# Both turns of the expert stage by DMA transpose, gated products in deeper rings, down products two pairs behind

### What does this kernel compute?

```python
top_w, top_idx = jax.lax.top_k(weights, 2)
comb = zeros_like(weights).at[arange(N)[:, None], top_idx].add(top_w)
xb = flat.astype(bfloat16)                       # 2048 x 512
ge = einsum('nh,eih->nei', xb, wg)               # 352 wide
ue = einsum('nh,eih->nei', xb, wu)
he = sigmoid(ge) * ue
de = einsum('nei,ehi->neh', he, wd)              # 512 wide
routed = (comb[:, :, None] * de).astype(float32).sum(axis=1)
return x + shared_out + routed
```

### What does the change do?

Both turns become DMA transposes issued by SP, straight from SBUF to SBUF, one for each tile: XS to XT, and HE to HT. PE and ACT no longer take part in them, and banks 6 and 7 of PSUM are free of them. HE has four places instead of two, HT three pairs instead of two. The down product of pair j stands at `tb + j + LAG` with LAG = 2, so between one and two pairs later in PE's list than before; its eviction and its scatter move with it. The four shared-expert products of the stage use bank 6 instead of 4. The gathers keep their places in POOL's list.

```diff
+LAG = 2
...
-        HT = [xf[:, 2048 + 768 * i:2816 + 768 * i].rearrange("p (k n) -> p k n", k=3) for i in range(2)]
-        HE = E[:, 2, 0, 0:384].bitcast(BF).rearrange("p (a n) -> p a n", a=2)
+        h2 = E[:, 2, :, :].rearrange("p k t -> p (k t)").bitcast(BF)
+        HT = [h2[:, 1536 + 768 * i:2304 + 768 * i].rearrange("p (k n) -> p k n", k=3) for i in range(3)]
+        HE = h2[:, 0:1536].rearrange("p (a n) -> p a n", a=4)
...
+        s_xt = [sem(f"xt{i}") for i in range(4)]
+        s_ht = [sem(f"ht{i}") for i in range(6)]
...
-        bank_of = {q: 4 if ndq <= i < ndq + nb else (6, 7, 5, 4)[(i - ndq - nb) % 4] if i >= ndq else 7 if q[0] == "C" else 6 for q, i in dq.items()}
+        bank_of = {q: 6 if ndq <= i < ndq + nb else (6, 7, 5, 4)[(i - ndq - nb) % 4] if i >= ndq else 7 if q[0] == "C" else 6 for q, i in dq.items()}
...
-        te = tb + NP + 3.0
+        te = tb + NP + 3.2
...
-                e.wait_ge(s["de2"], 2 * BETWEEN[dq[q] - ndq] + 1)
+                e.wait_ge(s["de"], listed + dq[q] - ndq)
...
-                if item == last[nb]:
-                    e.wait_ge(s["xte"], NP)
-                elif item == last[nb + 1]:
-                    e.wait_ge(s["hte"], NTILE)
-                elif item in last[nb + 2:nb + 4]:
+                if item in last[nb + 2:nb + 4]:
...
-                    e.wait_ge(s["xt"], j - 3)
+                    for a in range(2):
+                        e.wait_ge(s_xt[2 * (j % 2) + a], 16 * (j // 2 - 1))
...
+        def turn_slots(j, a):
+            q = 2 * j + a
+
+            def f(e):
+                if q == 0:
+                    e.wait_ge(s["xsa"], 16)
+                    e.wait_ge(s["gu"], len(gi))
+                elif q == 1:
+                    e.wait_ge(s_xs[0], 16)
+                else:
+                    e.wait_ge(s_xs[j % 4], 32 * (j // 4) + 16 * min(2, NTILE - 2 * j) - (0 if j % 4 else 16))
+                if q >= 4:
+                    e.wait_ge(s["g2"], q - 3)
+                e.dma_start_transpose(XT[j % 2][:, :, 128 * a:128 * a + 128], XS[j % 4][:, a, :])\
+                    .then_inc(s_xt[2 * (j % 2) + a], 16)
+            sp.at(tb + j - .7 + .2 * a, f)
...
-                if q == 0:
-                    e.wait_ge(s["xte0"], 1)
-                elif q == 1:
-                    e.wait_ge(s["xte"], 1)
+                e.wait_ge(s_xt[2 * (j % 2) + a], 16 * (j // 2 + 1))
...
-                if q >= 2:
-                    e.wait_ge(s["ht"], q - 1)
-                e.scalar_tensor_tensor(HE[:, a, 0:352], TH[:, a, 0:352], 1.0, PS[:, 2 * a + 1, 0:352],
+                if q >= 4:
+                    e.wait_ge(s_ht[(q - 4) % 6], 16 * ((q - 4) // 6 + 1))
+                e.scalar_tensor_tensor(HE[:, q % 4, 0:352], TH[:, a, 0:352], 1.0, PS[:, 2 * a + 1, 0:352],
...
         def turn_hidden(j, a):
             q = 2 * j + a
-            bank = PS[:, 7, :].bitcast(BF)[:, 0:768].rearrange("p (k a n) -> p k a n", k=3, a=2)
-
-            def mm(e):
+
+            def f(e):
                 if q == 0:
                     e.wait_ge(s["hp"], 1)
-                    e.wait_ge(s["de"], listed)
-                else:
-                    e.wait_ge(s["hte"], q)
                 e.wait_ge(s["h2"], q + 1)
-                for k in range(3):
-                    ins = e.transpose(bank[:, k, a, :], HE[:, a, 128 * k:128 * k + 128], identb[:, :])
-                ins.then_inc(s["ht"], 1)
-            pe.at(tb + j + (.9 if a == 0 else 1.1), mm)
-
-            def evac(e):
-                e.wait_ge(s["ht"], q + 1)
-                if q == 0:
-                    e.wait_ge(s["yb"], 4)
-                    e.wait_ge(s["gu"], tuse[3] + 1)
-                if q >= 4:
-                    e.wait_ge(s["d2"], q - 3)
-                e.activation(HT[j % 2][:, :, 128 * a:128 * a + 128], bank[:, :, a, :], ACT.Copy)\
-                    .then_inc(s["hte"], 1)
-            act.at(tb + j + (.98 if a == 0 else 1.18), evac)
+                if q >= 6:
+                    e.wait_ge(s["d2"], q - 5)
+                e.dma_start_transpose(HT[j % 3][:, :, 128 * a:128 * a + 128], HE[:, q % 4, :]).then_inc(s_ht[q % 6], 16)
+            sp.at(tb + j + .4 * a + .4, f)
 
         def down(j, a):
             r = 2 * j + a
 
             def mm(e):
-                e.wait_ge(s["hte"], r + 1)
+                e.wait_ge(s_ht[r % 6], 16 * (r // 6 + 1))
                 if r >= 2:
                     e.wait_ge(s["de2"], r - 1)
-                if a == 0 and j - 1 in BETWEEN:
-                    e.wait_ge(s["de"], listed + BETWEEN.index(j - 1) + 1)
                 for it in range(3):
-                    ins = e.matmul(PS[:, 4 + a, :], HT[j % 2][:, it, 128 * a:128 * a + 128],
+                    ins = e.matmul(PS[:, 4 + a, :], HT[j % 3][:, it, 128 * a:128 * a + 128],
                                    big[:, bass.ds(expert[r] + (2816 + 512 * it), 512)],
                                    start=(it == 0), stop=(it == 2))
                 ins.then_inc(s["d2"], 1)
-            pe.at(tb + j + 1 + (.2 if a == 0 else .65), mm)
+            pe.at(tb + j + LAG + (.35 if a == 0 else .75), mm)
...
-            dve.at(tb + j + 1 + (.38 if a == 0 else .82), evac)
+            dve.at(tb + j + LAG + (.53 if a == 0 else .92), evac)
...
-            pool.at(tb + j + 1 + (.48 if a == 0 else .92), place)
+            pool.at(tb + j + LAG + (.63 if a == 0 else 1.02), place)
```

More of the change, by code:

```diff
@@ L1206, in when @@
                 n = last.index(item)
-                return tb + BETWEEN[n] + 1.7 if n < nb else tb + NP + 2.1 + n * 2.5
+                return tb + BETWEEN[n] + 1.85 if n < nb else tb + NP + 2.1 + n * 2.5
             if item == ("R", 3):
@@ L1590, in shared_down @@
             i = last.index(item)
-            dve.at(tb + BETWEEN[i] + 1.84 if i < nb else sum_at("sum", i), evac)
+            dve.at(tb + BETWEEN[i] + 1.97 if i < nb else sum_at("sum", i), evac)
         def add_base(blk, nt):
@@ L1695, in gather_slots @@
             pool.at(tb + j - 3.1 if j > 1 else when(("G", 3, 0)) + (.9 + .005 * j) * dt_, f)
-        def turn_slots(j):
-            bank, spare = PS[:, 6, :].bitcast(BF), PS[:, 7, :].bitcast(BF)
-            def mm(e):
-                if j == 0:
-                    e.wait_ge(s["de"], listed)
[L1703 to L1718, removed]
-            def evac(e):
[L1721 to L1732, removed]
@@ L1743, in mm @@
                     e.wait_ge(s["h2"], q - 1)
-                if q == 0:
-                    e.wait_ge(s["xte0"], 1)
-                elif q == 1:
-                    e.wait_ge(s["xte"], 1)
+                e.wait_ge(s_xt[2 * (j % 2) + a], 16 * (j // 2 + 1))
                 if a == 0:
-                    if j:
-                        e.wait_ge(s["xte"], j + 1)
                     if j and j % 4 == 0:
@@ L1851, in xattn_moe @@
             gather_slots(j)
-            turn_slots(j)
             for a in range(min(2, NTILE - 2 * j)):
+                turn_slots(j, a)
                 gate_up(j, a)
```

### What did one profiled run look like?

The page is one execution under the profiler, slowest core; times in us unless marked ns, Lnnn a source line. Parts: engine busy times, 40 slices in busy tenths (PEclk is TensorE's granted clock), DMA queues, the critical chain, the costliest instruction groups (busy, mean ns, idle before and its releaser), DMA issues.

```text
span 701.5 us, 12406 instructions
## 1 busy us (share of the span) xinstructions
PE 626.4 (89%) x4018; PEld 263.2 (38%) x4018; DVE 509.5 (73%) x982; ACT 472.8 (67%) x662; POOL 364.0 (52%) x497
## 2 busy tenths in 40 slices
PE   4779989999999999999999988898996798788988
PEld 3623333333333333333332222354443455444522
DVE  2487899999999999999999997544582333333585
ACT  3654999899898998998988889633223554445411
POOL 5466564566575655846752542355248555555400
PEclk9865999999999999999999999999999798999978
DMA  8543245354454446343433411559832222222185
GB/s 296 175 134 100 58 132 154 97 184 118 131 153 139 130 144 171 119 142 104 141 111 95 131 50 46 121 135 219 188 64 83 70 82 68 76 73 72 61 282 205
DMA packets 64989, 88.64 MB, mean 126 GB/s; under 512 B 12624, under 2 KB 45264, under 8 KB 63904
## 3 DMA queue, kind: packets, MB, share of 16 engines
q1 hardware_dynamic: 60032, 68.72, 32.0%
q0 software_dynamic: 4896, 19.14, 11.1%
HBM read 63.75 MB, written 32.74 MB: 138 GB/s over the span
## 4 chain that ended last, share of the span: by engine, by line
PE 64%; DVE 11%; issue 9%; ACT 6%; DMA 4%; POOL 3%; another core or an unknown queue 3%; SPq 1%; ACTq 0%; POOLq 0%; DVEq 0%
PE PS L1075 16%; PE PS L982 11%; PE PS L1047 8%; DVE MX L988 7%; PE PS L1757 5%; PE PS L841 5%; PE PS L1570 4%; PE PS L1298 3%; PE PS L1820 3%; PE PS L836 2%; ACT E L1061 2%; PE PS L1715 1%; PE PS L929 1%; PE PS L1795 1%
## 5 line engine op out<-in xcount | busy, mean ns | idle before, releaser
L988 DVE TENSOR_REDUCE MX<-PS 128x1 f32<-128x512 f32 x512 | 322.3, 684 | 20.2 <-PE PS L982 18.8
L1061 ACT ACTIVATE E<-PS 128x1024 f32<-128x1024 f32 x256 | 253.5, 1020 | 34.0 <-PE PS L1047 29.9
L982 PE MATMUL PS<-BIG 53*128 53x512 f16 x512 | 130.6, 397 | 15.0 <-DVE MX L988 13.5
L1075 PE MATMUL PS<-E,BIG 128*32 128x512 f32 x1024 | 136.9, 606 | 2.0 <-ACT E L1061 2.0
L1047 PE MATMUL PS<-BIG 55*128 55x512 f16 x512 | 102.2, 385 | 8.2 <-ACT E L1061 3.5
L875 POOL TENSOR_TENSOR ML<-BIG,ML 128x512 f32<-128x512 f32 x30 | 38.3, 1275 | 105.3 <-ACT BIG L851 105.3
L982 PEld LDWEIGHTS PS<-BIG 53*128 53x128 f16 x512 | 33.9, 94 | 143.2 <-DVE MX L988 130.0
L1779 DVE SCALAR_TENSOR_TENSOR E<-WP,PS 128x352 bf16<-128x352 f32 x39 | 20.3, 521 | 85.5 <-ACT WP L1769 78.6
L1757 PE MATMUL PS<-BIG,CT 128*128 x312 | 57.6, 331 | 15.9 <-ACT CT L1731 9.5
L851 ACT ACTIVATE BIG<-PS,BIG 128x256 f32<-128x256 f32 x64 | 35.7, 560 | 28.9 <-PE PS L836 17.4
L1047 PEld LDWEIGHTS PS<-BIG 55*128 55x128 f16 x512 | 26.3, 94 | 49.3 <-ACT E L1061 19.4
(11 more groups left out here) (260 smaller groups left out, 944.9 us busy)
## 6 DMA issues: line engine op xcount, KB each, us to landing
scr_parts<-WP SPq DMA_DIRECT2D x96, 128.0 KB
BIG<-scr_parts SPq DMA_DIRECT2D x64, 192.0 KB
BIG<-in_we POOLq DMA_DIRECT2D x8, 1088.0 KB, 13.3
scr_u<-ML SPq DMA_DIRECT2D x32, 256.0 KB, 2.9
X<-in_x SPq DMA_DIRECT2D x8, 512.0 KB, 6.6
CT<-in_ctx SPq DMA_DIRECT2D x8, 512.0 KB, 3.9
ML<-scr_u SPq DMA_DIRECT2D x16, 256.0 KB
ML<-scr_recs SPq DMA_DIRECT2D x16, 256.0 KB
```

What stands on the lines that cost most here:

```text
L982: e.matmul(PS[:, yi[name] % 3, :], QK[rows, qb(u), 0, j0 + jj, 128 * tt:128 * tt + 128], QK[rows, qb(u), 1, j0 + jj, :], start=True, stop= ...
L988: e.tensor_reduce(MX[:, g % 2, c:c + 1], PS[:, yi[name] % 3, :], AX.X, ALU.max)\
L1061: e.activation(E[:, st, 2 * jj:2 * jj + 2, :], PS[:, slot(name):slot(name) + 2, :], ACT.Exp, scale=1 / 1024).then_inc(s["rc"], 1)
L1075: ins = e.matmul(PS[32 * hh:32 * hh + 32, AVB, :], VT[:, b % 2, st, 4 * (g % 4) + hh, :], E[:, st, hh, :], start=(st == 0), stop=(st == 3))
```

### How fast was the old version?

| | before |
|---|---|
| median of 3 runs | 698.57 us (694.91 to 701.50) |
| the profiled execution | 703.33 us, span 701.5 us, mean granted clock 0.948 |
| PE, DVE, ACT, POOL busy over the span | 626.4, 509.5, 472.8, 364.0 us |
| expert stage, first tanh to last scatter issued | 547.1 to 665.3 us |
| 20 us from 600 us: PE, DVE, ACT, POOL busy | 16.1, 6.7, 8.3, 11.7 us |
| DMA engines' mean share in the same 20 us | 0.29, then 0.20 |
| granted clock, 545 to 550, 550 to 560, 580 to 590 us | 0.50, 1.00, 0.66 |

### What was expected?

POOL's unshortened queue of gathers and scatters was taken as the bound: last scatter near 640 us instead of 665, a 25 us ceiling. Other effects taking half left a 12 us gain, 687 us, range 674 to 732.

### Did it help?

Change in run time: +0.75%.

| | before | after |
|---|---|---|
| median of 20 runs | 698.38 us (694.86 to 705.65) | 702.81 us (698.36 to 708.23) |
| ratio after to before, 95% interval | | 1.0075 (1.0053 to 1.0097) |
| the profiled execution | 703.33 us | 704.92 us |
| PE, DVE, ACT, POOL busy | 626.4, 509.5, 472.8, 364.0 us | 614.2, 509.9, 437.1, 364.8 us |
| first gate product begins | 531.34 us | 534.44 us |

The change made the kernel slower by 0.75%. Ratios in this document compare fast runs alone and so can differ from the quotient of the medians beside them; of the ten runs of the kernel with the row turns ahead, further down, three were slow, and its 693.06 us is the median of all ten (691.74 us of the seven fast).

What follows compares the result with a forecast made beforehand.

Steps and rivals of the forecast that it cites:

- the stated range: Whole kernel: 674 to 732 us around the predicted 687 us.
- POOL works through, so its last scatter comes near 640 us: Routed-expert stage: POOL's queue behind the first down product puts its last scatter near 640 us instead of 665.
- The sum: Routed-expert stage: first down product about 10 us in, then 39 scatters and some 27 gathers, 66 x 1.28 = 84 us.
- halved for everything else: Late gathers, tanh and product between gate banks, lower clock and longer drain should take half of the 25 us ceiling.
- Some 25 us of work were to leave PE: Routed-expert stage: turns of hidden products (13.0 us) and of both halves of the gathered rows leave PE.
- POOL's 5.1 us a pair: Routed-expert stage: four gathers or scatters a pair, 0.98 us each plus 0.30 us between, of roughly 5.7 us a pair.
- PE's stalls: Routed-expert stage: PE stalls where gathered rows are late; ACT waited 4.80 us for one pair.
- the first down product: Routed-expert stage: it comes about 10 us after the stage begins, two pairs and a DMA turn.
- The price of a turn: DMA turns: a pair's four move 448 KB, estimated 5.8 us by a plain load of 512 KB in 6.6 us.
- the rival: SP's queue: turns take 7.6 us a pair, gate products wait, 38 us added, 737 us; slower by over 1%: 0.34.
- beside the gathers: DMA turns: all go through one queue, in order, beside the gathers; no size given for that.
- The longer drain: Stage's end: one of four effects that together should take half of the 25 us ceiling; no size of its own.

### Why was the prediction wrong?

The time went the other way. Forecast were 687 us and a gain of 12 us; measured were 702.81 us, 0.75% more than before, inside the stated range.

**The main cause.** It is the order of SP's one list. All 78 turns go through it in order, and the change puts product turns ahead of row turns in it, so that a gated product which is not there yet holds up the rows for the next gate product. The PE time that the DMA turns free (12.4 us less busy between 530 and 665 us) is not gained: gate products wait 22.3 us for row turns, where before they waited 9.5 us for ACT's copies of the rows. With only the row turns moved earlier in that list the kernel took 693.06 us, 0.9867 of before (0.9823 to 0.9912), where the change as made has 1.0075 (1.0053 to 1.0097): 2.1% for the order alone (1.5% by the medians). SP stood 31.2 us at products not yet made, and 10.0 us in the other order (with 15.6 us more at row turns whose place was not free); the gate products waited 22.3 and 9.1 us for their rows.

**What starts many of these waits is open.** ACT's tanh comes between the gate product and the gated product. In the kernel after, eight of 39 tanhs began 1.1 to 4.3 us after their gate product had ended and ACT was free, mostly in waits for which the profile names no releaser (five, 26.6 us), and some 19 of SP's 31 us were spent behind these eight. The order of the list decides how far such a stall reaches; where the stall comes from is not shown.

**The step that failed: POOL works through, so its last scatter comes near 640 us.** The sum gave POOL 66 gathers and scatters of 1.28 us, 84 us, behind the first scatter. The count is right (27 gathers and 39 scatters), but from 553.18 us, the first scatter, to 671.10 us, the end of the last, are 117.9 us, so POOL idled 33 us in between, almost as much as before (68 of them, 87 us, in 124.9 us). A floor from one engine's work was taken for the pace, halved for everything else, and the order of the new queue was never asked for. By the waits in the code, POOL's scatters wait for down products, these for product turns, and POOL's gathers stand behind its scatters; the row turns wait for both. So a stall can go round through POOL's list, SP's list and PE.

**Four readings behind that step were off.** Some 25 us of work were to leave PE; it was busy 12.4 us less, in part because the gate products took 64.4 us instead of 57.6. POOL's 5.1 us a pair was called almost level with a pair's 5.7 us. The stage begins at 533 us and not at 547, so that a pair takes 6.7 us, and POOL was not level. PE's stalls were put down to gathered rows that come late, from a wait of 4.80 us of ACT before its copy at 607.17 us; PE had turned those rows by 602.65 us, and the wait is one that the profile calls remote. PE stood only 3.9 us at gathered rows in the whole stage before. And the first down product was put 10 us behind the start of the stage; in the kernel after it comes 15.7 us behind the first gate product (550.17 and 534.44 us). That the first scatter still fell near the place that the sum gives it (547 and 10, 557 us; measured 553.18) is luck, of a start read 14 us too late and a delay taken too short.

**The gathers do matter, but not as the sum has it.** With half of the gathers left out the kernel after took 687.80 us. In that run POOL's time, the traffic on the DMA engines and ACT's unexplained waits (4.6 us instead of 26.6) all fell together, while POOL still stood idle ahead of its scatters. The effects were not separated.

**The price of a turn came out near, in part by luck.** It was estimated at 5.8 us a pair, from a plain load and by the bytes; measured were four turns of 1.30 us of SP's queue, 5.2 us, whether a turn had 128x384 or 128x512. What the rival feared, 7.6 us a pair, did not come. Its mechanism, gate products waiting for row turns, did. A row turn mostly took 2.8 to 3.1 us from the start of its issue until PE was released. The Trainium skill, "VectorE: DVE Perf Modes", section "The three transpose paths", gives 1309 ns for a 128x128 block by the DMA crossbar and 390 ns on TensorE. This trace has no DMA turn of a single block to set beside it, only 1.2 us of SP's queue for three or four blocks, and the landing behind it; on TensorE two groups of turns in the kernel before have means of 229 and 254 ns for one block, without ACT's copy, which is under the page's figure.

**Turns are not free where nobody waits for them.** The prediction said "beside the gathers" and gave it no price. Beside the kernel before, 78 turns with no reader in the stage cost 7.7 us (1.0110). The packets of gathers and scatters took 0.182 us instead of 0.140, but PE did not wait longer for gathered rows (2.3 us instead of 3.9); what grew were ACT's unexplained waits, 44.4 us instead of 25.6, and PE's for ACT's copies of turned products, 11.1 instead of 1.5.

**"The longer drain."** It was named without a size. The lag of two pairs and the rings, with both turns left on PE, cost 0.48% (703.03 us), and made the drain, from the last gate product to the last scatter, 2.6 us longer. The start of the stage was not named at all: from the first gather to the first gate product it took 6.5 us with the rows turned by DMA and 4.3 to 4.5 us with the rows turned by PE, in all seven kernels that have all gathers.

**Parts do not add up.** Against the lag alone (1.0048), row turns by DMA changed nothing (1.0047), and product turns gave 0.5% (1.0002), with intervals that just overlap. Both together (1.0075) are not told apart from the lag alone, and both in the better order gave 1.8% (0.9867), which is clear of it. The same page of the Trainium skill has the rule, in "Rules for kernel authors", that a 128x128 transpose goes to TensorE where PSUM can take it. The change as made agrees with it; the run with row turns ahead does not, and there the measurement decides.

**What stays open.** What ACT waits for. How much of the half gathers' gain is POOL's own time, how much the gathers' traffic, and how much ACT's stalls. Two queues for the turns were not tried: the Trainium skill, "DMA: Bandwidth & Descriptors", section "Silent corruption: two transposing streams in flight at once", says that turns issued from SP and from ACT can corrupt each other unless one stream waits for the whole of the other. No run here shows that.

### What carries over to other kernels?

When work moves from an engine into a DMA queue, write down that queue's list in order and ask what each entry waits for: put the transfer that the next matmul needs ahead of those with pairs of slack. Price each entry by what the queue gives it (here 1.30 us), and count the traffic against the transfers that were there already. An engine's total work is a floor; before taking it for the pace, see in the trace whether the engine works through. And where the profile names no releaser for a wait, look up when the work in question was done before giving the wait a cause.

### What did the runs show of the hardware?

A DMA turn of 128x384 takes SP's queue as long as one of 128x512 (medians 1200 and 1216 ns), so at these two sizes the number of turns counts there and not their size.

With both turns by DMA and all gathers, PE's own sequencer was held up at times. The register operations ahead of the gate products are even in the kernel before (count, then ns min/median/max):

```profile
L1757 PEldq FUSED_REGOPS  x273: 46/46/46, 531.3 to 659.5; - x137
```

after:

```profile
L1733 PEldq FUSED_REGOPS  x273: 2/46/707, 534.5 to 662.5; - x137
```

and with half of the gathers:

```profile
L1733 PEldq FUSED_REGOPS  x273: 46/46/46, 528.6 to 644.2; - x137
```

They reach 912 ns with the row turns ahead, and 46, 92 and 107 ns at most with row turns alone by DMA, with product turns alone, and with the idle turns beside the kernel before. Gate products break into pieces there, as in this timeline of the kernel after:

```profile
576.56 0.47 PE L1733 MATMUL PS<-BIG,CT 128*128 x2 [0.72 <-DMA CT<-SW]
577.30 0.31 PE L1733 MATMUL PS<-BIG,CT 128*128 x1 [0.28 <-issue]
578.01 0.46 PE L1733 MATMUL PS<-BIG,CT 128*128 x2 [0.40 <-issue]
578.75 0.62 PE L1733 MATMUL PS<-BIG,CT 128*128 x3 [0.29 <-issue]
```

Eight matmuls that take 1.36 us elsewhere take 2.8. What holds them is not shown.

Nor is the releaser of ACT's longest waits, which the profile calls remote. They are in every kernel, and differ widely:

| kernel | ACT's remote waits, 530 to 672 us |
|---|---|
| before | 25.6 us |
| before, with idle DMA turns | 44.4 us |
| after | 26.6 us |
| after, row turns ahead in SP's list | 56.8 us |
| after, half of the gathers | 4.6 us |

With the row turns ahead every fourth tanh in the middle of the stage, one in some 13.5 us, begins 3.6 to 7.5 us after its gate product has ended.
